# Eight index buffers for the expert scatters, and engine orders planned anew

## What was changed

`yidx` has eight buffers in place of four, and the write of a tile's indices waits for the scatter six tiles less in the same ring of two (`u - YR + 2`), that is for the tile eight before it and no longer for the one four before it. In `WORK` seven loads and stores of the planner are shorter: XI and XB 2.8 to 2, AS 2.8 to 1.8, LW1 2.6 to 2.4, YL 8.4 to 6, YF 8 to 5.5, OU 2.8 to 1.8 us (the first and the last such lines are shown). TensorE's durations in six chains of layer 0 are taken 8% longer in the planner, and all the offsets in `PULL` are new.

```diff
+YR = 8
 
 HD, HE = 4, 4
 NW_CHUNKS = E + NS + 3
...
-        "XF": "SP 10", "XI": "SP 2.8", "GE": "SP 3.5", "WR": "SP 8",
+        "XF": "SP 10", "XI": "SP 2", "GE": "SP 3.5", "WR": "SP 8",
-        "YF": "SP 8", "FS": "ACT 2.45 DVE 3.45", "FU": "ACT 1.05 DVE 2.48", "OU": "SP 2.8"}
+        "YF": "SP 5.5", "FS": "ACT 2.45 DVE 3.45", "FU": "ACT 1.05 DVE 2.48", "OU": "SP 1.8"}
...
-PULL = {"start": -2703.1, "rows": 1399.92, "late": -2603.19, "rest": -2136.41, "norm": -2219.42, "route": 841.15,
-        "prep": 2319.18, "split": -277.07, "att": -52.16, "mlp": 1965, "lambda": -4239.01, "gamma": -431.42,
-        "again": -695.95, "dot": -2440.36, "spill": 2496.71, "tails": -1606.94, "tables": 123.42,
-        "weights": -9209.48, "lx": -4038.92, "lw": -313.49, "x": -34.16, "up": 4668.83, "down": 3382.12,
-        "load1": -4698.48, "yl": -2402.91, "comb": -3691.36, "turn": -1731.29, "rank": -23.28, "lru": 50.77,
-        "mlp1": 2047.53, "shared": 2377.76, "yf": 7525.51, "fin": 2816.14, "out": 3114.54}
+PULL = {"start": -517.96, "rows": 6356.53, "late": 4655.96, "rest": -3587.61, "norm": -3425.22, "route": 1716.01,
+        "prep": 3832.47, "split": -5132.66, "att": -476.87, "mlp": -468.98, "lambda": -4976.46, "gamma": -2644.98,
+        "again": -650.59, "dot": -1133.7, "spill": 8856.53, "tails": -507.7, "tables": 2974.62, "weights": -11399.9,
+        "lx": 279.76, "lw": -6615.8, "x": -475.48, "up": 7312.69, "down": 1087.32, "load1": -6549.09, "yl": -2555.51,
+        "comb": -1821.34, "turn": -525.06, "rank": 3172.02, "lru": 725.46, "mlp1": 1062.78, "shared": -514.67,
+        "yf": 1105.57, "fin": -1769.89, "out": -1185.27}
...
-               "DVE": [(tile_stage("Ed", u - 4), "POOL")] if u >= 4 else []}[e]
+               "DVE": [(tile_stage("Ed", u - YR), "POOL")] if u >= YR else []}[e]
...
+                if e == "PE" and p in ("start", "norm", "route", "prep", "att", "mlp"):
+                    us *= 1.08
...
-        yidx = sb("yidx", [P, 4, 4], I32)
+        yidx = sb("yidx", [P, YR, 4], I32)
...
-                        g.indirect_dma_start(ys[q], bass.IndirectOffsetOnAxis(ap=yidx[:, u % 4, j:j + 1], axis=0),
+                        g.indirect_dma_start(ys[q], bass.IndirectOffsetOnAxis(ap=yidx[:, u % YR, j:j + 1], axis=0),
...
-                    if u >= 4:
-                        dve.wait_ge(ysd[u % 2], sent_before(u - 2, u % 2))
+                    if u >= YR:
+                        dve.wait_ge(ysd[u % 2], sent_before(u - YR + 2, u % 2))
-                    v.scalar_tensor_tensor(out=yidx[:, u % 4, 0:j], in0=xg[:, u % XR, 0:j, 129], scalar=tbe[:, i[0], i[1]:i[1] + 1],
+                    v.scalar_tensor_tensor(out=yidx[:, u % YR, 0:j], in0=xg[:, u % XR, 0:j, 129], scalar=tbe[:, i[0], i[1]:i[1] + 1],
```

## The computation

```python
xn = _layernorm(x)                       # x: (8, 1024, 128)
s = _L0_attn_ref(xn, ...)                # linear attention, 16 heads, then MLP 128 -> 512 -> 128
g = _silu(_L0_ffn_ref(xn, ...))          # 8 experts (gelu, hidden 256), top 2, product with three expm
x = x + s * g
xn = _layernorm(x)
s = _L1_attn_ref(xn, ...)                # recurrence with 32 complex states, then MLP 128 -> 512 -> 128
g = _silu(_L1_ffn_ref(xn, ...))          # 8 routed experts (swiglu, hidden 256), top 2, + 2 shared experts
x = x + s * g
```

## Baseline

| | us |
|---|---|
| median of three runs | 1231.24 |
| lowest, highest | 1230.9, 1235.54 |
| profiled execution, its own time | 1240.56 |
| its span | 1238.7 |
| TensorE (PE) busy | 1004.7 (81%) |
| VectorE (DVE) busy | 813.1 (66%) |
| ScalarE (ACT) busy | 697.0 (56%) |
| GpSimd (POOL) busy | 638.7 (52%) |

### One profiled run, no edit

The page is one execution under the profiler, slowest core; times in us unless marked ns, Lnnn a source line. Parts: engine busy times, 40 slices in busy tenths (PEclk is TensorE's granted clock), DMA queues, the critical chain, the costliest instruction groups (busy, mean ns, idle before and its releaser), DMA issues. The chain is left out here.

```text
span 1238.7 us, 21772 instructions
## 1 busy us (share of the span) xinstructions
PE 1004.7 (81%) x6457; PEld 874.1 (71%) x6457; DVE 813.1 (66%) x2614; ACT 697.0 (56%) x1313; POOL 638.7 (52%) x811
## 2 busy tenths in 40 slices
PE   3278678799999986789999979889999999987740
PEld 3277668588888875467778768778888888876630
DVE  6999887156755845457884686886655764764428
ACT  5245644947665555588886538593464634642214
POOL 0376537777744676453736272315714775545540
PEclk9588989799999988889999989999999999989985
DMA  9273256245433427744422236346423355986547
GB/s 305 84 143 117 68 177 186 80 148 155 138 92 112 135 90 230 234 112 143 155 73 80 81 117 215 109 142 203 147 94 107 116 176 182 312 302 207 186 157 231
DMA packets 114459, 190.15 MB, mean 154 GB/s; under 512 B 18008, under 2 KB 75368, under 8 KB 113640
## 3 DMA queue, kind: packets, MB, share of 16 engines
q1 hardware_dynamic: 96168, 151.17, 40.3%
q0 software_dynamic: 18176, 37.60, 8.8%
HBM read 130.92 MB, written 68.40 MB: 161 GB/s over the span
## 5 line engine op out<-in xcount | busy, mean ns | idle before, releaser
L1262 POOL DMA_INDIRECT ys<-yo,yidx x312 | 309.5, 992 | 335.7 <-DVE yo L2249 164.0
L1038 POOL DMA_INDIRECT xs<-zp,sli x256 | 259.3, 1013 | 182.4 <-DVE sli L1853 107.8
L1289 PEld LDWEIGHTS bank<-ew,hid 128*128 128x128 f32 x1248 | 158.8, 201 | 25.1 <-ACT hid L1689 11.0
L1289 PE MATMUL bank<-ew,hid 128*128 128x129 f32 (+1 forms) x1248 | 164.6, 285 | 14.5 <-ACT hid L1689 7.9
L1289 PE MATMUL bank<-lf,hid 128*128 128x128 f32 x1024 | 124.7, 282 | 14.6 <-DVE hid L2353 12.9
L1289 PEld LDWEIGHTS bank<-lf,hid 128*128 128x128 f32 x1024 | 122.0, 198 | 19.7 <-DVE hid L2353 9.7
L1698 ACT ACTIVATE hid<-bank,ew 128x256 f32<-128x256 f32 (+1 forms) x108 | 59.7, 568 | 114.7 <-PE bank L1281 91.8
L1279 PE MATMUL bank<-xhi,ew 128*128 128x256 f32 (+1 forms) x216 | 77.4, 358 | 23.2 <-DMA ew<-wall 13.8
L1476 PE MATMUL bank<-xt,ew 128*128 128x256 f32 (+1 forms) x216 | 80.4, 505 | 18.9 <-ACT hid L1689 7.1
L2244 DVE TENSOR_TENSOR yo<-bank,ew 128x258 f32<-128x258 f32 x78 | 31.2, 422 | 88.2 <-PE bank L1289 46.7
L2249 DVE TENSOR_TENSOR yo<-bank,ew 128x256 f32<-128x256 f32 (+1 forms) x54 | 29.2, 541 | 74.2 <-PE bank L1289 60.8
(11 more groups left out here) (369 smaller groups left out, 2413.7 us busy)
## 6 DMA issues: line engine op xcount, KB each, us to landing
ew<-wall SPq DMA_DIRECT2D x54, 706.0 KB
ew<-wall SPq DMA_DIRECT2D x54, 322.5 KB
xg<-xs SPq DMA_DIRECT2D x48, 260.0 KB
yy<-ys SPq DMA_DIRECT2D x8, 1032.0 KB
yy<-ys SPq DMA_DIRECT2D x8, 1024.0 KB, 5.9
xg<-xs SPq DMA_DIRECT2D x60, 130.0 KB
ys<-yo,yidx POOLq DMA_INDIRECT x312
xs<-sel_in SPq DMA_DIRECT2D x32, 130.0 KB, 3.1
```

The costliest lines, as they stand in the source:

```text
L1038: g.indirect_dma_start(xs[SET_OF[layer][b]], bass.IndirectOffsetOnAxis(ap=sli[:, c, t:t + 1], axis=0), zp[:, n % ZR, k, :], None).then_inc ...
L1262: g.indirect_dma_start(ys[q], bass.IndirectOffsetOnAxis(ap=yidx[:, u % 4, j:j + 1], axis=0), yo[:, u % 2, j, 0:w], None).then_inc(ysd[u % ...
L1289: ins = mm(bank[:, o * n:(o + 1) * n], hid[:, h, j * P:(j + 1) * P], w(k), start=(k == 0), stop=(k == len(slots) - 1))
```

## Forecast, written ahead of the run

TensorE was taken to bound the middle of the run, but not its two ends. From 1231 us, 6 for the buffers and 6 for the new orders came off: 1219 us, 8 chances in 10 between 1194 and 1243 us.

## Measured

New time over old: 1.0065, so slower.

The changed kernel takes 1244.43 us against 1235.6 us, medians of 20 runs each: ratio 1.0065, 95% interval 1.0044 to 1.0086. It is slower by 8 to 9 us. The execution that was profiled took 1253.68 us and is the longest of the 20; its mean granted clock of TensorE, 0.915, is the lowest of them (their median is 0.928). So totals of its page overstate the difference, and what follows goes by where waits stand and by the pairs of experiments.

A forecast was written before the change was run, and what follows sets the result against it.

The forecast's parts named there:

- The gain of the eight index buffers: Second layer's expert tiles at the end: of VectorE's 24.1 us wait ahead of index writes, about 6 us is won.
- the quarter that was taken as gain: Share of VectorE's 24.1 us index-write wait taken as won by splitting and gating the next tile meanwhile, about 6 us.
- The gain of the new orders: TensorE's 144 us idle between 100 and 1200 us: shorter planned loads free other work, estimated gain 5 to 8 us.
- The sum: Whole kernel: 1231 us less 6 for the buffers and 6 for the new orders gives 1219 us.
- The way to the slower side that was named: Late weights and results where DMA is 0.76 busy: TensorE loses about 15 us, 1246 us; slower by over 0.5% given 0.26.

## Review

### Why the prediction was wrong

- **The main cause.** The new orders made the kernel slower, not the buffers: with the old orders and eight index buffers alone it took 1235.81 us, ratio 0.9989 (0.9965 to 1.0014). The new orders leave GpSimd no slack in the first layer, where it waits for other engines for only 2.6 us between 230 and 472 us, and VectorE, and then TensorE, wait behind it. With 230 small GpSimd operations of that layer taken out, the new orders gained 1.72% (1224.21 us) and the old ones 0.27% (1232.92 us), and the new orders were then the faster ones by 0.8%. So the load on GpSimd decides whether the new orders win or lose: the swing is 1.45%, 18 us, with 0.5% of uncertainty. That it got so full because routing scatters moved in among the result scatters is read from the orders; no run moved them alone.
- **What the plan had wrong about GpSimd is only in part known.** The planner, which works out the orders from entered durations, counts each scatter too short: 230.7 us of planned work took 242.6 us on the chip. With the measured lengths in it GpSimd becomes the limit of the new orders in the planner too, and they get 9.4 us longer. But the old ones get 6.2 us longer, and the promise only falls from 21 to 18 us, while on the chip it ended 8 to 9 us the other way. So the short entries are a part of the cause, and not most of it; no run had orders planned with corrected ones.
- **The gain of the eight index buffers was put at 6 us: under the old orders it is 1 us, with 3 us of uncertainty.** VectorE's waits ahead of the index writes were expected to come back mostly on the result tile, and a quarter of them to be won. They came back only in part: VectorE's 24.1 us ahead of the index writes went, and the result tile's wait for the same scatters rose from 36.5 to 45.1 us under the old orders. The 15.5 us that VectorE did save moved the time by no more than the uncertainty; the quarter that was taken as gain was a term with no row behind it.
- **The gain of the new orders was put at 6 us: with the buffers in place they cost 8 to 9 us. This step failed in its sign.** It took TensorE's idle time as what could be won, and shorter loads in the plan as the means. In the profiled executions the idle time did fall, from 1238.7 - 1004.7 = 234.0 us to 1251.5 - 1030.0 = 221.5 us, but the same 6457 matrix products were busy 25.3 us longer; that execution of the changed kernel had the lowest clock of 20, so the 25.3 us are likely more than a usual execution would show. What was not asked is which engine the new orders would fill instead. Before the change GpSimd waited 22.2 us for VectorE's result tile between 200 and 480 us, and after it 0.9 us.
- **The sum started too low.** It went from 1231 us, a median of three runs; the median of 20 runs of the kernel before is 1235.6 us.
- **The way to the slower side that was named, loads that land late in the busy stretch from 1000 to 1100 us and cost TensorE 15 us there, gave nearly the measured time, 1246 us, by another road; that it came so near is luck.** In that stretch the DMA engines were busy 0.59 of the time after 0.76, and TensorE 86.86 us after 89.73. TensorE's waits for rows and weights did rise over the run, from 24.6 to 39.4 us, but 12.1 of these 14.8 us stand ahead of 760 us, nearly all in the first layer's tiles. With up weights loaded for only the first three tiles of each layer both orders gained much, 1244.43 to 1222.37 us for the new and 1235.24 to 1220.95 us for the old, and the difference between these gains is within the uncertainty. The last result of the first layer's MLP hardly moved by it under the new orders (473.6 to 472.3 us). Loads may carry a part of the loss; the part that is shown lies in the first layer, on GpSimd.
- **What stays open.** Without the small operations the new orders are ahead by some 10 us, where the planner promised 21. The rest goes in the second layer's expert tiles. In the profiled executions the new orders were 3.7 us ahead at the last result of the first layer's MLP and 20.5 us ahead where the result scatters of the second layer's tiles start, but 12.2 us behind at the last of them, where the plan has them 21.2 us ahead; without the small operations they were 35.3 us ahead and then only 7.8. Why is not known. From the last scatter of the third set of tiles to TensorE's last product its waits for rows and weights are 19.6 us in the kernel before and 21.9 us in the changed one, too little apart to account for it. Moving the routing scatters of batches 6 and 7 back behind the tiles, with all else as in the new orders, wasn't tried: VectorE's list has work that waits for all of these scatters ahead of later tiles, and the engines would wait for each other for ever.

### What to carry to other kernels

When idle time of the main engine is counted as a possible gain, look for the engine that the new order fills, and ask what happens if that one falls behind: here it was GpSimd, and taking work from it was worth 1.72% under the new orders and 0.27% under the old ones. Correct the planner's entries for that engine too, since an engine that is planned without a gap gives each too short entry on as delay. But put corrected entries in for the old and the new order alike before they are blamed: here they took 3 us from a promise of 21. A deeper buffer has no worth of its own; the eight index buffers were worth nothing that the runs can tell under one order and 55 us under another that was planned with them.

### What the runs showed of the hardware

A GpSimd operation on 128 x 1 elements takes 0.19 us, and now and then over 1 us. In the trace after, one such stands inside a VectorE operation that reads two tensors from SBUF:

```profile
313.40 0.19 POOL L1055 TENSOR_TENSOR one<-one 128x1 f32<-128x1 f32 x1
313.66 1.04 POOL L1061 TENSOR_TENSOR one<-one 128x1 f32<-128x1 f32 x1
314.79 0.19 POOL L1055 TENSOR_TENSOR one<-one 128x1 f32<-128x1 f32 x1
```

```profile
313.44 1.22 DVE L2194 TENSOR_TENSOR tmp<-ab,r 128x1024 f32<-128x1024 f32 x1
314.69 1.22 DVE L2195 TENSOR_REDUCE adg<-tmp 128x8 f32<-128x1024 f32 x1
```

The long one ends at 314.70 us, 0.04 us after VectorE's operation, and the next small one, beside a VectorE operation with one input, takes 0.19 us again. The Trainium skill, "SBUF — State Buffer", section "SBUF: two separate sides", says that a VectorE operation with two SBUF inputs and a GpSimd operation that reads SBUF take a shared pair of ports by turns, each for the whole instruction; these rows agree.

TensorE's granted clock was lower where it stood idle more: between 300 and 400 us a mean of 0.91, between its two levels of 1.2 and 2.4 GHz, with 85.43 us busy in the kernel after, and 0.98 with 96.66 us busy before. One such stall, from the timelines of VectorE and TensorE in the kernel after:

```profile
275.83 0.43 DVE L2247 TENSOR_TENSOR yo<-bank,ew 128x258 f32<-128x258 f32 x1 [7.49 <-DMA ys<-yo,yidx]
```

```profile
268.91 0.39 PE L1283 MATMUL bank<-ylo,m0h 128*128 128x512 f32 x1
...
276.31 2.08 PE L1409 MATMUL bank<-aw,xz 128*128 128x128 f32 x8 [6.77 <-DVE yo L2247]
...
280.32 0.63 PE L1283 MATMUL bank<-ylo,m0h 128*128 128x512 f32 x1
```

VectorE waits 7.49 us for a scatter of GpSimd, and TensorE 6.77 us for VectorE's result write. After it the granted clock is 0.50 from 276.3 to 283.0 us, the lower of its levels, and a 128 x 512 product takes 0.63 us where the same one took 0.39 us ahead of the stall. So this stall behind GpSimd's queue cost more than its own length. Over the profiled execution the matrix products were busy 1004.7 us before (mean granted clock 0.927), 1030.0 us after (0.915), and 1008.7 us with the new orders without the small GpSimd operations (0.936).
